# Routing weight applied behind the tile's product; later weight loads in pieces

### What does this kernel compute?

```python
# layer 1 feed-forward: 16 experts of 176 and a shared one of 704, dense over all tokens
combine = (one_hot(topk_idx, E) * topk_w[..., None]).sum(1)      # routing weights
shared = _silu_mul(x @ shared_gate_up.T, SI) @ shared_down.T * sigmoid(x @ shared_gate_vec.T)
for w_gu, w_d, cw in experts:
    h = _silu_mul(x @ w_gu.T, I)
    acc = acc + h @ w_d.T * cw[:, None]
# layers 2 and 3, attention ("maps"): depends on ctx alone until it meets x
query = einsum('bnc,dc->bnd', ctx, Wq) + bq ; key = einsum('bnc,dc->bnd', ctx, Wk) + bk
attention = softmax(einsum('bnd,bmd->bnm', query, key))          # (256, 256) for each batch
x_m = einsum('bln,bmn->blm', layernorm(x), attention)
# layer 2 feed-forward: W2 @ fwht(silu(W1 x) * (W3 x)); layer 3: 8 experts, top 2, and a shared one
```

### Which lines change?

The multiplication by the routing weight moves in VectorE's order: from the start of the next tile's turn (before that tile's product, after this tile's side work) to right behind this tile's product, ahead of the side work. The four map weights are loaded first among the loads of this step. The load of f1b (18 column tiles, 6912 KB) is cut into 6 and that of f2w into 2 pieces; SyncE issues piece n only when n tiles' products are done (semaphore f_m). Two places of side work for layer 3's second router move by one.

```diff
--- before.py
+++ after.py
@@ -233,12 +233,15 @@
         ("wk", wk, 0, "qk"), ("wq", wq, 0, "qk"),
         ("wvT1", wvT, 0.5, "value"), ("wo1", wo, 0.5, "value"),
         ("f1r", fr[1], 2, "route"), ("f1a", f1a, 2, "f1a"),
-        ("f1b", f1b, 3, "f1b"), ("am2q", aw[0], 3, "map"), ("am2k", aw[1], 3, "map"), ("f2w", f2w, 3, "f2"),
-        ("am3q", aw[2], 3, "map"), ("am3k", aw[3], 3, "map"),
+        ("am2q", aw[0], 3, "map"), ("am2k", aw[1], 3, "map"), ("am3q", aw[2], 3, "map"), ("am3k", aw[3], 3, "map"),
+        ("f1b", f1b, 3, "f1b"), ("f2w", f2w, 3, "f2"),
         ("f3r", fr[3], 4, "route"), ("f3w", f3w, 4, "f3"),
     ]
     load_count = {name: (group, 16 * sum(1 for _, _, s2, g2 in LOADS if g2 == group and s2 <= step))
                   for name, _, step, group in LOADS}
+    PIECES = {"f1b": 6, "f2w": 2}
+    for name, pieces_of in PIECES.items():
+        load_count[name] = (load_count[name][0], 16 * pieces_of)
 
 
     SPLIT_AT = NT - 4
@@ -331,7 +334,7 @@
     put_attention(3, 0, P3 + 2, P3 + 3, P3 + 5, P3 + 6, P3 + 7, P3 + 8, P3 + 9)
     put_norm(3, 0, P3 + 9, P3 + 10, P3 + 12, P3 + 13, P3 + 14, P3 + 15, P4, P4 + 1, P4 + 2)
     put_attention(3, 1, P4 + 2, P4 + 5, P4 + 7, P4 + 9, P4 + 11, P4 + 13, P4 + 15)
-    put_norm(3, 1, P4 + 17, P4 + 19, P4 + 20, P4 + 22, P4 + 23, P4 + 24, P4 + 26, P5, P5 + 1)
+    put_norm(3, 1, P4 + 17, P4 + 19, P4 + 20, P4 + 22, P4 + 23, P4 + 24, P4 + 25, P4 + 27, P5 + 1)
     put(P5 + 3, "residual", 3, 0)
 
     cmb_at = {w[1:]: p // 2 for p in beside for w in beside[p] if w[0] == "cmbT"}
@@ -369,6 +372,7 @@
     @block.sync
     def _(sp):
         reached = 0
+        paced = 0
 
         def store_rows(l, h):
             n = (E1 if l == 1 else E3) + 1
@@ -391,6 +395,13 @@
                         store_rows(1, 0)
                     begin(sp, step)
                 reached = step
+            if name in PIECES:
+                n = -(-dst.shape[1] // PIECES[name])
+                for a in range(0, dst.shape[1], n):
+                    paced += 1
+                    sp.wait_ge(S("f_m"), paced)
+                    sp.dma_start(dst[:, a:a + n, :], dram[name][:, a:a + n, :]).then_inc(S("ld_" + group), 16)
+                continue
             full = tuple(slice(None) for _ in dst.shape)
             sp.dma_start(dst[full], dram[name]).then_inc(S("ld_" + group), 16)
         store_rows(3, 0)
@@ -1787,11 +1798,11 @@
 
             for g in range(FN + 1):
                 if g:
-                    if WEIGHTED[g - 1]:
-                        weighted(g - 1)
                     rows_lo(g - 1)
                 if 0 < g < FN:
                     silu_up(g)
+                if g < FN and WEIGHTED[g]:
+                    weighted(g)
                 if g == 1:
                     dve.wait_ge(S("a_out"), HEADS2)
                     residual("A1", 1)
```

### What did one profiled run look like?

One profiled execution on the slowest core, in us unless ns is written; L12 is line 12 of the kernel. 1 busy time (PEld: TensorE's weight loads), 2 busy tenths in 40 slices (PEclk: granted clock), 3 DMA queues, 4 the chain that ended last, 5 costly groups with the idle time before them and its releaser, 6 DMA issues.

```text
span 1047.2 us, 15667 instructions
## 1 busy us (share of the span) xinstructions
PE 922.8 (88%) x5322; PEld 755.6 (72%) x5322; DVE 728.0 (70%) x1301; ACT 643.8 (61%) x1251; POOL 484.4 (46%) x480
## 2 busy tenths in 40 slices
PE   5277677568999999999887999889999999999998
PEld 1033233247899999999876787777888888888887
DVE  6799998885677767776654466777666565567544
ACT  5857764664777777777554565654667645454553
POOL 0266562143666666666442334345344544344342
PEclk8589989687999999999999899999999999999999
DMA  9200100003000000000039111111111410021121
GB/s 315 117 0 1 60 1 0 1 0 153 1 1 2 2 1 2 1 2 2 1 118 364 44 60 52 41 61 51 49 53 58 156 81 1 1 72 51 51 64 48
DMA packets 16602, 55.97 MB, mean 53 GB/s; under 512 B 2961, under 2 KB 4089, under 8 KB 15149
## 3 DMA queue, kind: packets, MB, share of 16 engines
q1 hardware_dynamic: 4333, 34.01, 8.5%
q10 hardware_dynamic: 12192, 20.98, 6.5%
HBM read 53.82 MB, written 1.16 MB: 52 GB/s over the span
## 4 chain that ended last, share of the span: by engine, by line
PE 44%; DVE 16%; issue 8%; POOL 7%; DMA 4%; ACT 3%; ACTq 1%; SPq 0%; DVEq 0%; POOLq 0%
PE psum L418 12%; PE psum L420 12%; PE psum L419 12%; POOL a_P L1931 3%; DMA am_wk<-in_am3k 3%; DVE a_max L1652 2%; POOL a_rk L1860 2%; DVE psum L1579 2%; POOL a_rq L1868 2%; DVE psum L1779 2%; PE psum L806 1%; PE psum L732 1%; PE psum L670 1%; ACTq L1082 1%; ACT f_h_hi L852 1%
## 5 line engine op out<-in xcount | busy, mean ns | idle before, releaser
L418 PE MATMUL psum<-x_norm_T_hi,f_wgu_hi 128*128 128x512 f32 x400 | 161.8, 405 | 13.8 <-DVE f_h_lo L1786 12.9
L420 PE MATMUL psum<-x_norm_T_hi,f_wgu_lo 128*128 128x512 f32 x400 | 157.9, 395 | 0.0
L419 PE MATMUL psum<-x_norm_T_lo,f_wgu_hi 128*128 128x512 f32 x400 | 157.2, 393 | 0.0
L418 PE MATMUL psum<-f_wd_hi,f_h_hi 128*128 128x256 f32 x400 | 122.7, 307 | 0.1
L1786 DVE TENSOR_TENSOR f_h_lo<-psum,f_h_hi 128x512 fp32r<-128x512 f32 x100 | 69.1, 691 | 75.7 <-ACT f_h_hi L852 75.7
L852 ACT ACTIVATE f_h_hi<-psum 128x512 fp32r<-128x512 f32 x100 | 59.2, 592 | 98.8 <-DVE psum L1779 98.5
L419 PE MATMUL psum<-f_wd_lo,f_h_hi 128*128 128x256 f32 x400 | 113.4, 284 | 0.0
L420 PE MATMUL psum<-f_wd_hi,f_h_lo 128*128 128x256 f32 x400 | 113.4, 283 | 0.0
L1579 DVE TENSOR_TENSOR psum<-f_silu,psum 128x512 f32<-128x512 f32 x100 | 69.2, 692 | 60.2 <-PE psum L420 36.6
L1952 POOL TENSOR_TENSOR m_dBu<-m_du,m_Bs 128x1024 f32<-128x1024 f32 x32 | 76.2, 2381 | 67.7 <-DVE m_du L1377 24.8
L1873 POOL TENSOR_TENSOR f_wgu_lo<-f_w,f_wgu_hi 128x512 fp32r<-128x512 f32 x44 | 56.8, 1291 | 97.3 <-ACT f_wgu_hi L852 97.3
(11 more groups left out here) (316 smaller groups left out, 2654.7 us busy)
## 6 DMA issues: line engine op xcount, KB each, us to landing
f_cw<-r_rows ACTq DMA_DIRECT2D x38, 256.0 KB, 3.1
f_wb<-in_f1b SPq DMA_DIRECT2D x1, 6912.0 KB, 22.0
f_w<-in_f3w SPq DMA_DIRECT2D x1, 5376.0 KB, 16.7
f_wa<-in_f1a SPq DMA_DIRECT2D x1, 3840.0 KB, 11.8
w_raw<-in_w0raw SPq DMA_DIRECT2D x1, 3072.0 KB, 17.9
f_w<-in_f2w SPq DMA_DIRECT2D x1, 3072.0 KB, 31.1
f_cw<-r_rows ACTq DMA_DIRECT2D x12, 224.0 KB, 3.0
f_cw<-r_rows ACTq DMA_DIRECT2D x12, 192.0 KB, 2.8
```

The costliest lines, as they stand in the source:

```text
L418: mm(out, wh, xh, start=start, stop=False, **kw)
L419: mm(out, wh, xl, start=False, stop=False, **kw)
L420: return mm(out, wl, xh, start=False, stop=stop, **kw)
```

### How long did it take before?

| what | value |
| --- | --- |
| median of 3 runs | 1051.15 us (1043.31 to 1052.46) |
| the profiled execution, its own time | 1049.61 us |
| its span in the trace | 1047.2 us |
| busy TensorE, VectorE, ScalarE, GpSimd | 88%, 70%, 61%, 46% of the span |
| stage F, from its weight loads on | 544 us to the end |
| one product L1579, routing weight L1779, low part L1786 (VectorE) | 0.69, 0.70, 0.69 us |
| one high part L852 (ScalarE) | 0.59 us |
| load of f1b: size, issue to landing | 6912 KB, 22.0 us |
| load of f2w: size, issue to landing | 3072 KB, 31.1 us |
| starts of L1579 for tiles 0, 1, 2, 3 | 532.9, 541.8, 547.6, 552.9 us |
| starts of L1779 for tiles 3, 4, 5, 6 | 556.1, 566.6, 571.4, 577.4 us |
| rows of tile 4's routing weights issued (ScalarE's queue) | 551.9 and 552.4 us |
| in the chain that ended last: wait for the last map weight, am3k | 546.6 to 577.2 us |

### What did the forecast say?

The prediction took TensorE to bound the last stage nearly everywhere. It summed 11 us behind the loads plus 6 from low parts minus 1 for later side work, 16 us off 1051.15, to 1035 us, range 1023 to 1045 us.

### Faster or slower?

Faster: a run takes 2.7% less time than it did.

The changed kernel takes 1021.27 us, median of 4 runs (1020.92 to 1024.15), beside 1051.81 us for the kernel before on the same chip (4 runs): 0.9733 of the time, 95% interval 0.9679 to 0.9787. Its profiled execution took 1024.15 us, with a span of 1021.1 us. 1021.27 us lies 1.7 us under the lower end of the predicted range.

What follows compares the result with a forecast made beforehand.

Steps and rivals of the forecast that it cites:

- loss in two kinds of place: Last stage: TensorE loses time behind the weight loads, 14.7 us, and in eight spread waits for low parts, 8.1 us.
- 11 us back behind the loads: Stretch behind the weight loads: 11 of 14.7 us come back; the rest is first-tile latency and side work.
- 14.7 us of idling and slow clock: Behind the weight loads: TensorE idles 2.7, 4.6 and 2.3 us; clock at 0.83 and 0.66 costs 1.7 and 3.4 us.
- routing rows wait behind one piece or two: Paced f1b loads: a piece takes about 3.2 us, a tile over 5, so rows no longer wait behind 10 MB.
- With the map weights first that wait goes: Behind the bulk loads: TensorE's 4.1 us wait for the last map weight disappears once map weights load first.
- 6 us from the low parts: Eight spread TensorE waits for the low part: 1.3 us off each, at most 8.1 us in all, counted as 6.
- minus 1 us for later side work: Side work starts up to 0.7 us later, so waits such as that for mixed weights may grow: 1 us lost.
- 1.3 us off the stretch from the end of side work to the finished low part: Each low-part wait: about 2.0 us becomes 0.7, as the copy runs beside the side work.
- The strongest way to the other side: Moved multiplication meets unlanded routing rows, blocking VectorE, while pacing keeps f1b from tile 10: 1056 us; chance of slower 0.06.
- 16 us in all, 1035 us: Whole kernel: 11 + 6 - 1 = 16 us off 1051.15 us, giving 1035 us.

### Why was the prediction right in its direction and low in its size?

The main cause. The changed kernel is faster by 21.4 us in its dense tiles, and two causes share this about evenly. First, the routing weight stands ahead of the side work, so ScalarE's copy runs beside that work: with VectorE's order changed alone the tiles took 10.3 us less and the kernel 0.9897 of its time. Second, the loads no longer hold back the tiles behind them: with the loads' part alone tiles 1 to 9 took 10.6 us less, all tiles 9.0 us less (a fall of TensorE's granted clock to 0.65 in one tile cost 1.6), and the kernel took 0.9890 of its time. The last 2.1 us come only with both. Within the loads what counts is the length of the run in which a partition's bytes are laid out (9 KB in place of 54), together with the map weights being first. In the old order of VectorE, one unpaced transfer with short runs gave tiles 1 to 9 in 43.93 us, the paced pieces 43.91, whole loads 55.28. Whether the pace does anything beside the new order was not measured.

- The bound, TensorE in nearly all of the last stage, with loss in two kinds of place: right. Both were there, and each fell away when its part was made alone.
- 11 us back behind the loads, out of 14.7 us of idling and slow clock: right in size; the loads alone gave 10.6 us, the whole change 12.2 us in tiles 1 to 9. The 14.7 us count the slow clock for idle time too. Taken over the busy time alone (5.4 us at 0.83, 7.7 us at 0.66) the clock is worth 3.5 us and not 5.1, and the sum is 13.1 us.
- That "routing rows wait behind one piece or two", because pieces go out one per tile: the wrong mechanism. With all pieces issued at once the rows got through as well (tiles 1 to 9 in 43.94 us), and so they did beside one uncut transfer of short runs. Queue depth was not what held them. The two queues share the DMA engines and pass about one packet for one (91 and 91 in 12 us with whole loads), and a bulk packet of 54 KB took 2.2 us there, one of 9 KB 0.4 us.
- "With the map weights first that wait goes": it goes, but alone it is worth nothing (1.0008, 0.9979 to 1.0038), since VectorE's wait for routing rows grows from 4.1 to 11.3 us in its place. The prediction put it down as one of two separate losses; they can only be had together, as the whole change has them.
- 6 us from the low parts, capped at the 8.1 us of that wait, minus 1 us for later side work: the mis-sized term. Instead of 5 us it measured 10.3 us over all tiles and 10.8 us from tile 9 on. With VectorE's order changed alone, TensorE's wait for low parts from 600 us on fell from 8.1 to 1.2 us, so that part was 6.9 us for 6. The minus 1 had the wrong sign: the other waits fell by 1.5 us together. A wait of 1.8 us for a router vanished and that for the mixed weights fell from 1.3 to 0.5 us, but one for GpSimd's weight parts grew from 0.7 to 2.2 us. And 2.4 us stood in no wait at all. A matmul is drawn 0.40 us long while the next starts 0.23 us after it, so a stall hides its first 0.17 us in the busy time, which fell from 428.34 to 425.99 us for the same 2426 matmuls. 6.9, 1.5 and 2.4 us are the 10.8.
- 1.3 us off the stretch from the end of side work to the finished low part: right as a stretch (2.1 and 0.7 us in the tile shown), but as a gain per tile partly luck. The weight's 0.7 us is only moved, not saved. A late tile fell from 5.28 to 3.91 us because 0.66 us of idling went and because a step of the side work took 0.73 us in place of 1.47. The prediction had no term for that. In all, VectorE was busy 5.5 us less from tile 9 to tile 99. The timelines show that such a step, begun beside GpSimd's operation, ended 0.28 us after it in both kernels; that GpSimd held it back is read from these times, and no run tests it.
- The two moved places of the layer 3 router were never run apart from the order. The vanished wait of 1.8 us for a router lies there, and 1.6 of the 10.3 us came after tile 80, so up to that much may be the places' and not the order's.
- The strongest way to the other side, a moved multiplication meeting rows that had not landed: it did not happen in the changed kernel (VectorE waited 1.2 us in all for rows, twice). With the order changed alone VectorE waited 4.8 us for rows where it had waited 4.4, and the first tiles gained nothing, 55.0 us beside 54.5. What took their gain was TensorE's wait for the last map weight, 10.8 us in place of 4.1.
- 16 us in all, 1035 us: the tiles gave 21.4 us. They would have given 1.5 us more but for a fall of the granted clock in tiles 45 and 46, which the kernel with the order alone does not have. The rest of the way to 1021.27 us goes with the spread ahead of the change: in ten traces in which the code up to there is the same, tile 1's product started between 535.0 and 543.1 us, and the kernel before ran between 1042.3 and 1053.5 us. From its median of 1046.34 us in the largest set (19 runs), 1021.27 us is 25 us away; against 1051.15 us it looks like 30.

On the queues the Trainium skill, page "DMA: Bandwidth & Descriptors", section "Queues, rings and completion order", says that each DMA engine goes round the queue rows that have work and drains a whole packet of one before it turns to the next. A packet there is typically 9 to 17 descriptors; in the profile it is here one partition's run. Counted that way the traces agree with the taking of turns: 91 packets of one queue beside 91 of the other, and 366 beside 413. By the same rule a bulk packet that lasts longer delays the other queue more, and so it was: 128 KB of rows landed after 9.4 us beside packets of 0.4 us, after 24.6 us beside 2.2 us, and after 65.7 us beside 7.6 us.

### What carries over to other kernels?

Where small, urgent transfers share the DMA engines with a bulk load, look at the bulk's run per partition before pacing it: with short runs (here 9 KB) the small ones got through, and the bulk landed 2 us later (24.6 for 22.4 us). Before counting a wait as a gain, ask what else was queued behind the same load; here, of two waits behind one load neither could be had alone. In a chain of engines put the step that another engine is to work on ahead of side work. Its worth was larger than the idling in one engine's row, so measure it tile by tile, and look at whether the side work itself has changed its length.

### What did the runs show of the hardware that was not expected?

- Cutting a 6912 KB load by partitions, 16 to a transfer, took all transfers together to 138 GB/s in the mean, where with whole loads 332 to 413 GB/s moved in windows of the same stage. The packets were of the same 54 KB, but took 7.6 us each in place of 2.2, and the routing rows landed after 65.7 us. With nothing to do TensorE's granted clock fell to half, 1.2 of 2.4 GHz; the windows of that kernel:

```profile
545.00:565.00 20.00, 13.16 (x88) 11.71 (x87) 5.12 (x11) 4.86 (x10) 3.97 (x4) 0.91 1.20 138
565.00:585.00 20.00, 0.00 (x0) 0.00 (x0) 0.00 (x0) 0.00 (x0) 0.00 (x0) 0.50 0.81 95
```

- The same bytes in one transfer, with only their order in DRAM changed, took the kernel with the map weights first from 1.0008 to 0.9883 of the time of the kernel before, while that transfer landed 2 us later (24.6 for 22.4 us).
- The two traces of the changed kernel differ by 5.7 us at tile 1 and agree within 0.1 us from there to tile 99. What differs ahead of it is TensorE's granted clock, 0.84 in the one and 0.71 in the other between 240 and 260 us, for instance.
- The granted clock can fall for about a tile in one trace and stay at 1.00 in another behind the same waits: 0.65 in tile 28 with the loads' part alone, 1.00 in the kernel before, both behind 4.2 us of idling in three waits. It cost 1.6 us.
- A VectorE step on 128x256 values of the mix took 0.41 us at its shortest. Begun beside an operation of GpSimd it ended 0.27 to 0.29 us after that one's end in the four cases read, and took 0.73 to 1.47 us. The products and routing weights, which work on PSUM, kept to 0.69 to 0.70 us.
